# Ternary feed forward: the integers of the inner rows on GpSimd, and gate products that wait for the gate alone

**Profiler page.** How to read it: one execution, slowest core, us unless ns; L and a number is a source line. 1 busy time by engine, 2 the same in 40 slices (tenths; PEclk the granted TensorE clock), 3 DMA queues, 4 the chain that set the end, 5 groups by cost and what they waited for, 6 DMA issues and landing times.

```text
span 3002.0 us, 38642 instructions
## 1 busy us (share of the span) xinstructions
PE 2426.3 (81%) x14610; PEld 1717.0 (57%) x14610; DVE 1729.3 (58%) x2874; ACT 1057.7 (35%) x1602; POOL 1526.5 (51%) x904
## 2 busy tenths in 40 slices
PE   2865899698899999658758559987978999995685
PEld 1763555487555555358557445546865555553574
DVE  4467555556555555565636675546565555556566
ACT  1322344122344444344522224431223444443344
POOL 1422678321577888425135137872236788782340
PEclk9688999799899999879858789997989999997797
DMA  3000000200000000000220010002100000000020
GB/s 99 25 1 27 13 3 3 85 23 27 22 3 13 6 8 3 11 11 4 50 86 2 1 32 8 4 6 80 43 16 13 10 8 10 3 3 11 11 53 30
DMA packets 101268, 64.86 MB, mean 22 GB/s; under 512 B 21113, under 2 KB 100320, under 8 KB 100832
## 3 DMA queue, kind: packets, MB, share of 16 engines
q1 hardware_dynamic: 101088, 62.47, 7.5%
HBM read 60.36 MB, written 2.10 MB: 21 GB/s over the span
## 4 chain that ended last, share of the span: by engine, by line
PE 71%; DVE 17%; ACT 4%; issue 3%; POOL 2%; DMA 1%; SPq 1%; DVEq 0%; PEldq 0%; POOLq 0%; ACTq 0%
PE PA L1505 13%; PE PA L1490 7%; PE PB L1490 7%; PE PTV L230 5%; PE PTV L1455 4%; PE PTV L232 4%; PE PTV L231 4%; PE PA L230 4%; PE PA L231 3%; PE PA L232 3%; PE PB L230 3%; DVE neg_max_parts L1873 3%; PE PB L231 2%; PE PB L232 2%; DVE stats L294 2%
## 5 line engine op out<-in xcount | busy, mean ns | idle before, releaser
L1330 POOL TENSOR_TENSOR p_sum<-p_sum,p 128x1024 f32<-128x1024 f32 x280 | 666.2, 2379 | 145.2 <-ACT p L1795 127.4
L1873 DVE TENSOR_REDUCE neg_max_parts<-PTV 128x2 f32<-128x1024 f32 x368 | 451.2, 1226 | 415.0 <-PE PTV L1455 414.9
L1505 PE MATMUL PA<-p,v 128*64 128x512 f32 (+1 forms) x1728 | 422.0, 603 | 6.3 <-ACT o_raw L1776 6.3
L1795 ACT ACTIVATE p<-PA 128x1024 f32<-128x1024 f32 x192 | 197.1, 1027 | 478.2 <-PE PA L1490 474.6
L1505 PEld LDWEIGHTS PA<-p,v 128*64 128x64 f32 (+1 forms) x1728 | 107.2, 136 | 180.1 <-issue 131.6
L1455 PE MATMUL PTV<-k_hi,q_hi 64*128 64x512 f32 x736 | 170.9, 459 | 34.4 <-DVE neg_max_parts L1873 34.2
L1795 ACT ACTIVATE p<-PB 128x1024 f32<-128x1024 f32 x192 | 196.2, 1022 | 1.6 <-PE PB L1490 1.5
L1891 DVE RECIPROCAL inv_sums<-PB 128x256 f32<-128x256 f32 x88 | 150.6, 1734 | 29.1 <-PE PB L1512 29.1
L394 PE MATMUL PA<-ident,XN 128*128 128x128 f32 x168 | 43.0, 436 | 152.6 <-DVE XN L364 152.6
L1455 PEld LDWEIGHTS PTV<-k_hi,q_hi 64*128 64x128 f32 x736 | 70.6, 187 | 151.1 <-issue 95.0
L1330 POOL TENSOR_TENSOR p_sum<-p,p 128x1024 f32<-128x1024 f32 x48 | 113.9, 2372 | 63.4 <-ACT p L1795 63.4
(11 more groups left out here) (571 smaller groups left out, 7225.1 us busy)
## 6 DMA issues: line engine op xcount, KB each, us to landing
experts_raw<-in_L_ffn_w_dram SPq DMA_DIRECT2D x48, 256.0 KB, 4.1
experts_raw<-in_L_ffn_w_dram SPq DMA_DIRECT2D x12, 512.0 KB, 5.9
X<-in_x_dram SPq DMA_DIRECT2D x3, 1024.0 KB, 8.8
qk_raw<-in_L_xattn_Wq_dram SPq DMA_DIRECT2D x24, 128.0 KB, 2.2
prep_raw<-in_L_xattn_Wk_dram SPq DMA_DIRECT2D x16, 128.0 KB, 2.3
prep_raw<-in_L_xattn_Wv_dram SPq DMA_DIRECT2D x16, 128.0 KB, 2.4
prep_raw<-in_L_xattn_WqT_dram SPq DMA_DIRECT2D x16, 128.0 KB, 2.4
prep_raw<-in_L_xattn_Wo_dram SPq DMA_DIRECT2D x16, 128.0 KB, 2.4
```

The source lines that it names most:

```text
L1330: pool.tensor_tensor(PS[g % 2][:], first, PR[s % R][:], ALU.add).then_inc(add_p, 1)
L1505: ins = pe.matmul(OB[ROWS[hd], :], V[n // 2 % 2][0:kk, c, (n % 2) * P + hd * DH:(n % 2) * P + (hd + 1) * DH], PR[s % R][0:kk, hd, :], star ...
L1795: act.activation(PR[s % R][:], src, ACT.Exp).then_inc(ex, 1)
L1873: dve.tensor_reduce(NMX[g % 2][:, i % 2, :, i // 2], both, AX.X, ALU.max, negate=True).then_inc(m_red, 1)
```

**Starting point.**

| what | value |
|---|---|
| time, median of 3 runs | 3003.48 us (3002.42 to 3005.16) |
| the profiled execution: its own time | 3003.77 us |
| the profiled execution: span in the trace | 3002.0 us |
| busy share of TensorE, VectorE, GpSimd, ScalarE | 81%, 58%, 51%, 35% |
| chain that ended last: TensorE, VectorE, ScalarE, GpSimd | 71%, 17%, 4%, 2% |
| rounding by GpSimd (L1148), 16 tiles | 18.0 us in all, 1122 ns each |
| integers by VectorE (L1137), 16 tiles | 678 to 1481 ns each, 1474 in the median |
| hidden rows by VectorE (L1118), 16 tiles | 1280 to 1281 ns each |
| granted TensorE clock from 214 to 225 us, and from 243 to 300 us | 0.50, 0.85 |

**Reference program.**

```python
def _weight_quant(w):
    scale = 1.0 / jnp.clip(jnp.mean(jnp.abs(w)), 1e-05)
    return jnp.clip(jnp.round(w * scale), -1.0, 1.0) / scale

def _act_quant(x):
    scale = 127.0 / jnp.clip(jnp.max(jnp.abs(x), axis=-1, keepdims=True), 1e-05)
    return jnp.clip(jnp.round(x * scale), -128.0, 127.0) / scale

def _bitlinear(x, w):
    return jnp.einsum('bsi,oi->bso', _act_quant(x), _weight_quant(w))

gate = jax.nn.silu(_bitlinear(x, w_gate))      # 256 -> 1024
up = _bitlinear(x, w_up)                       # 256 -> 1024
ffn = _bitlinear(gate * up, w_down)            # 1024 -> 256
x = x + jnp.tanh(g_ffn[0]) * ffn
```

**Patch.** Three things, all in the stage of the ternary feed forward. The signal of the two products is split in two: ScalarE's tanh waits for the gate products alone (`bg_ps`), VectorE's hidden rows wait for the up products (`bu_ps`). The gate products of the next tile wait until VectorE has made the gate (`b_gate`) and no longer until it has made the hidden rows; the up products wait for those (`b_hid`) as before. The pass that takes the constant off and writes the integers moves from VectorE, one tile later, to GpSimd, right behind its rounding. VectorE's hidden rows then wait for the integers of two tiles before (`b_hq`), where they waited for the rounding.

```diff
--- before.py
+++ after.py
@@ -1040,7 +1040,8 @@
                 act.activation(XQT[:, c, h * HALF:(h + 1) * HALF], BANKS[q + 1].bitcast(BF16)[:, 0:HALF],
                                ACT.Copy).then_inc(bx_t, 1)
 
-        bg_ps = signal("bit_gate_up")
+        bg_ps = signal("bit_gate_ready")
+        bu_ps = signal("bit_up_ready")
         b_tanh = signal("bit_tanh")
         b_gate = signal("bit_gate")
         b_hid = signal("bit_hidden")
@@ -1058,14 +1059,14 @@
             wv = [wq[n][:].rearrange("p (c w) -> p c w", c=c) for n, (_, c, _) in enumerate(QW)]
             for i in range(TT + 3):
                 if i < TT:
-                    if i:
-                        pe.wait_ge(b_hid, i)
-                    for n, buf in ((0, PA), (1, PB)):
+                    for n, buf, read, done in ((0, PA, b_gate, bg_ps), (1, PB, b_hid, bu_ps)):
+                        if i:
+                            pe.wait_ge(read, i)
                         for s in range(INNER // HALF):
                             for c in range(DC):
                                 ins = pe.matmul(buf[:, s * HALF:(s + 1) * HALF], XQT[:, c, i * P:(i + 1) * P],
                                                 wv[n][:, c, s * HALF:(s + 1) * HALF], start=c == 0, stop=c == DC - 1)
-                    ins.then_inc(bg_ps, 1)
+                        ins.then_inc(done, 1)
                 j = i - 2
                 if 0 <= j < TT:
                     pe.wait_ge(b_hq, j + 1)
@@ -1114,7 +1115,8 @@
                                              ).then_inc(b_gate, 1)
                     dve.wait_ge(b_gate, i + 1)
                     if i >= 2:
-                        dve.wait_ge(b_round, i - 1)
+                        dve.wait_ge(b_hq, i - 1)
+                    dve.wait_ge(bu_ps, i + 1)
                     dve.scalar_tensor_tensor(HH[i % 2][:], GA[i % 2][:], cgu[:, t1], PB[:, 0:INNER],
                                              ALU.mult, ALU.mult).then_inc(b_hid, 1)
                     dve.wait_ge(b_hid, i + 1)
@@ -1129,12 +1131,6 @@
                                                  ALU.mult, ALU.mult))
                     small.settle()
                     small.step(dve.tensor_scalar(hout[:, t1], hout[:, t1], tg[:, LAYERS:LAYERS + 1], None, ALU.mult))
-                q = i - 1
-                if 0 <= q < TT:
-                    dve.wait_ge(b_round, q + 1)
-                    if q >= 2:
-                        dve.wait_ge(b_htp, q - 1)
-                    dve.tensor_scalar(HQ[q % 2][:], HH[q % 2][:], -MAGIC, 127.0, ALU.add, ALU.min).then_inc(b_hq, 1)
                 o = i - 3
                 if 0 <= o < TT:
                     dve.wait_ge(b_out, o + 1)
@@ -1147,6 +1143,10 @@
                 pool.wait_ge(b_hscale, i + 1)
                 pool.tensor_scalar(HH[i % 2][:], HH[i % 2][:], hinv[:, i:i + 1], MAGIC, ALU.mult, ALU.add
                                    ).then_inc(b_round, 1)
+                pool.wait_ge(b_round, i + 1)
+                if i >= 2:
+                    pool.wait_ge(b_htp, i - 1)
+                pool.tensor_scalar(HQ[i % 2][:], HH[i % 2][:], -MAGIC, 127.0, ALU.add, ALU.min).then_inc(b_hq, 1)
 
         def hi_of(eng, hi, src):
 
```

**After the run.** Change in run time: -0.99%.

The changed kernel takes 2974.61 us (median of 4 runs, 2970.35 to 2977.51) where the kernel before takes 3004.32 us (median of 4 runs on the same chip, 3002.42 to 3006.25): a ratio of 0.9901, with a 95% interval from 0.9887 to 0.9914. That is 29.7 us less, 26 to 34 by the interval. The profiled execution took 2974.47 us, with a span of 2972.7 us.

The account below looks back on a forecast made before the run. VectorE was taken to set the pace in layer 0's ternary feed forward. Head 1.7, loop 12.3 and tail 2.5 us made 16.5 us a pass, 33 us in two, giving 2970 us, 2961 to 2979 in 8 of 10 cases.

Parts of the forecast that it names:

- That VectorE's write is on the path: Steady tile of layer 0's ternary feed forward: VectorE's integer write takes 1.40 of 6.42 us; without it, about 5.0 us.
- That the earlier gate products keep product, tanh and gate hidden: Loop: gate products start one VectorE pass earlier, so the next tile's product, tanh and gate stay behind maximum and scales.
- Head: Start of the first tile: tanh can start with the up product, at 213.94 or little later, not 215.97; about 1.7 us.
- Loop: First gate to eighth gate: 47.4 us becomes seven tiles at 5.0 us, 35.1 us, so 12.3 us less per pass.
- TensorE's low clock: Early tiles: products of four matmuls take 1.91 us at the low clock and may hold up some; about 1 us at stake.
- Tail: After the eighth gate, 13.6 us: the seventh tile's transposes and one down product leave it, about 2.5 us saved per pass.
- another pass like its 1.12 us: GpSimd's integer write in each tile: costs the same as its 1.12 us rounding, making about 2.3 us of GpSimd work.
- the sum: Head, loop and tail savings in layer 0's feed forward: 16.5 us in one pass, 33 us in two.
- The rival: Loop: GpSimd's two passes stall VectorE's gate and residual, 2.3 us lost per tile, period 7.3 us, about 3012 us; no separate chance.

**Why the prediction was right, and which of its terms were off.**

The prediction was 2970 us, 2961 to 2979, with faster at 0.93; measured were 2974.61 us, 29.7 us less than before. The main cause is that two things that lengthened the tiles of the ternary feed forward were taken away at once: VectorE's write of the integers, and the wait of the gate products for the hidden rows. From the gate of the first of the eight tiles to that of the eighth it took 47.3 us before and 34.1 after in the first pass, 47.1 and 34.1 in the second.

- **That VectorE's write is on the path (1.40 of 6.42 us a tile) and that its period without it is about 5.0 us: right, for four of the seven steps.** The gates stand 5.03 us apart. But VectorE set the pace of before only in the last four of the seven steps from gate to gate, which give 5.6 us of the 13.2 saved. In the first three, of 7.37, 7.38 and 6.82 us, the gate waited for products and tanh, and these give 7.6 us.
- **That the earlier gate products keep product, tanh and gate hidden behind VectorE's maximum and scales: right, and the gain hangs on it.** With the write moved and the old waits kept, the kernel took 2998.34 us beside 3003.08 of before, and the loop then ran through products, tanh and gate: 5.68 us a tile at TensorE's full clock, 7.22 in a tile where the granted clock fell (0.72 on average from 250 to 256 us). With the new waits and the write kept on VectorE it took 2991.42 us, its tile 6.42 us as before. The parts alone save 4.7 and 11.7 us, together 29.7; and in the profiled execution with the write moved alone the feed forward of both passes was 2.0 us longer than before, so that not even the 4.7 us are shown to come from it.
- **Head (the start of the first tile), 1.7 us: right.** The first gate starts 1.72 us earlier, as the tanh no longer waits for the up products.
- **Loop (first gate to eighth), 12.3 us saved in a pass: close, 13.2 and 13.0 measured.** The first three tiles have no residual addition and take 4.65 us, not 5.0.
- **TensorE's low clock, about 1 us at stake: it cost nothing in the early tiles.** The products took 1.9 us there, and VectorE still had no wait, since they now run beside its maximum and scales. The granted clock also rose sooner, at about 225 us; from 225 to 234 it was 1.00 where before it was 0.63 on average. That this rise follows from the busier TensorE (9.02 of the first 11 us, 5.45 before) was not tested by itself.
- **Tail (from the eighth gate to the end), 2.5 us saved in a pass: wrong, it became 1.15 us longer.** This is the term that was mis-sized, and the step behind it was that GpSimd's write would be "another pass like its 1.12 us" of rounding. The write takes 3.63 us. In the tail it stands on the path, and the rounding of the last tile first queues behind the write of the tile before. With the write done by multiply and add it took 1.04 us, the kernel 2968.29 us beside 2975.78 us for the changed one on the same chip, and the last residual came 11.1 us after the eighth gate in place of 14.4. The tail was then 2.0 to 2.1 us shorter than before, near the 2.5, and the feed forward of both passes 33.7 us shorter, where the prediction had added up 33. So the reasoning on the tail held and the price of the pass did not. In two passes the tails miss the sum by 7.3 us. That the time came within 5 us of the prediction is in part luck: the loops gave 1.6 us more than the sum, and about 2 us came from outside the feed forward of layer 0.
- **The rival, GpSimd's two passes stalling VectorE's gate and residual: it did not happen.** Its price, about 3012 us, counts the loop alone (seven tiles at 7.3 us are 3.7 us a pass more than 47.4); with the 1.7 us of the head it would have been about 3007. The gate takes 1208 to 1221 ns after the change and 1203 to 1222 before, and the residual 0.47 us in both. The Trainium skill ("SBUF — State Buffer", section "Who interferes with whom") states that a VectorE instruction with at most one input in SBUF, outside the modes that use both its ports, does not contend with GpSimd; the trace agrees, as gate, hidden rows and residual each read one input from PSUM and one from SBUF and their times stay the same. What the rival started from stands in the trace of before: VectorE's write took 1.47 us in the tiles where it ran beside GpSimd's rounding, and 0.68 us in the last tile of each pass, where GpSimd was idle. A kernel that keeps the write on VectorE, away from the rounding, was not run.

```profile
269.12 1.48 DVE L1137 TENSOR_SCALAR bit_hidden_ints<-bit_hidden 128x1024 bf16<-128x1024 f32 x1
...
270.91 0.68 DVE L1137 TENSOR_SCALAR bit_hidden_ints<-bit_hidden 128x1024 bf16<-128x1024 f32 x1
```

- **What the slow form nearly cost.** Rounding and integers take GpSimd 4.92 us a tile, VectorE's period is 5.03. In the first three tiles, of 4.65 us, GpSimd was the slower of the two and fell behind: its rounding started 0.22 us after the scales of the first tile and 1.07 us after those of the fourth. The two buffers hid that, and VectorE never waited. The prediction counted 2.3 us for GpSimd; that the 4.92 still fitted, with 0.11 us to spare, was luck.

The Trainium skill ("GPSIMD Engine Reference", section "4.1 Engine selection") says that an elementwise pass of GpSimd with one input runs at roughly line rate. For multiply and add the runs agree: 1.05 us for 1024 elements in each partition, where VectorE's maximum over the same elements takes 1.22. For add and minimum they do not: 3.63 us. The measurement decides.

**What to carry to other kernels.**

When an engine is relieved, look for the loop that stands right below it: here a chain through product, tanh and gate stood close under VectorE's own work in most tiles and above it in the first three, and only taking both away gave the gain, 29.7 us against 4.7 and 11.7 for the parts. Cost a pass that is moved to another engine by a row of that engine with the same operations, not only the same shape: on GpSimd two passes over the same elements took 1.05 and 3.63 us. And follow the moved work into the tail, where there is no next tile to hide it.

**What the runs showed of the hardware that was not expected.**

- GpSimd's tensor-scalar pass over 128 x 1024 elements took 1.05 us for multiply then add, 2.78 us for a single add, 3.63 us for add then minimum and 3.64 us for add then add. The type of the output (f32 or bf16) made no difference for multiply then add, nor for add then minimum. Other pairs were not tried.
- In the kernel with the write moved and the old waits kept, TensorE's clock fell within the loop. It was 0.72 on average from 250 to 256 us, between two stretches at 1.00, and the gate products of the tile took 1.89 us in place of 1.04. TensorE had waited 1.97 us for the hidden rows before them, as it had in the tile before, where the clock stayed up. What decided between the two tiles stays open. The stretch of 250 to 256 us (length, busy us of TensorE, its weight loads, VectorE, ScalarE and GpSimd, granted clock, DMA):

```profile
250.00:256.00 6.00, 4.03 (x17) 1.64 (x16) 4.83 (x9) 0.81 (x2) 5.07 (x3) 0.72 0.00 0
```
